# One recurrence order, the last attention's weight products formed early, and buffer alignment in a gated cross-attention stack

**Trace summary.** How to read it: one execution, slowest core, us unless ns; L and a number is a source line. 1 busy time by engine, 2 the same in 40 slices (tenths; PEclk the granted TensorE clock), 3 DMA queues, 4 the chain that set the end, 5 groups by cost and what they waited for, 6 DMA issues and landing times.

```text
span 757.9 us, 9981 instructions
## 1 busy us (share of the span) xinstructions
PE 611.6 (81%) x3345; PEld 441.1 (58%) x3345; DVE 550.4 (73%) x908; ACT 323.6 (43%) x501; POOL 328.4 (43%) x273
## 2 busy tenths in 40 slices
PE   5702898878687999999999999995897474799657
PEld 3401675444466788888888888873454232688425
DVE  6998867898775656466565756549799789935895
ACT  2533543676433333333333433332576274424143
POOL 5731242323223666566656665632234437400163
PEclk9955899999789999999999999996999888989878
DMA  7700000700011533323333342001000000000001
GB/s 262 232 0 1 0 1 5 299 1 1 23 63 49 188 120 138 124 97 135 119 126 118 118 145 97 29 0 56 2 1 1 1 0 1 1 1 1 0 0 56
DMA packets 23896, 49.47 MB, mean 65 GB/s; under 512 B 3139, under 2 KB 13461, under 8 KB 23477
## 3 DMA queue, kind: packets, MB, share of 16 engines
q1 hardware_dynamic: 23860, 49.02, 18.9%
HBM read 47.82 MB, written 1.19 MB: 65 GB/s over the span
## 4 chain that ended last, share of the span: by engine, by line
PE 54%; DVE 22%; ACT 5%; issue 4%; POOL 2%; POOLq 0%; ACTq 0%; DVEq 0%
PE ps L1787 24%; PE ps L1796 11%; DVE EX L1228 3%; DVE MX L1224 3%; DVE LN L1068 2%; PE ps L1655 2%; PE ps L1691 2%; PE ps L1926 2%; PE ps L1642 2%; ACT EX L877 1%; DVE T L1557 1%; PE ps L1582 1%; PE ps L1893 1%; DVE ST L1050 1%; PE ps L1995 1%
## 5 line engine op out<-in xcount | busy, mean ns | idle before, releaser
L710 POOL TENSOR_TENSOR HE<-HE,CE 128x512 f32<-128x512 f32 x64 | 103.4, 1617 | 108.8 <-DVE HE L1340 102.4
L1340 DVE TENSOR_TENSOR HE<-SGE,ps 128x512 f32<-128x512 f32 x68 | 46.4, 682 | 90.9 <-ACT SGE L901 90.8
L901 ACT ACTIVATE SGE<-ps 128x512 f32<-128x512 f32 x68 | 40.8, 600 | 161.2 <-PE ps L1787 161.2
L1787 PE MATMUL ps<-LH,WH 128*128 128x512 f32 x272 | 86.0, 397 | 2.6 <-DVE HE L1340 2.6
L1787 PE MATMUL ps<-LL,WH 128*128 128x512 f32 x272 | 86.1, 397 | 0.0
L1787 PE MATMUL ps<-LH,WL 128*128 128x512 f32 x272 | 85.9, 396 | 0.0
L1346 DVE TENSOR_TENSOR HLE<-HE,HHE 128x512 fp32r<-128x512 f32 x64 | 50.9, 795 | 16.4 <-ACT HHE L908 16.4
L1787 PEld LDWEIGHTS ps<-LH,WH 128*128 128x128 f32 x272 | 51.0, 188 | 15.2 <-issue 3.4
L1582 PE MATMUL ps<-IDENT,LN 128*128 128x128 f32 x128 | 26.3, 368 | 41.0 <-DVE LN L1068 20.7
L1787 PEld LDWEIGHTS ps<-LH,WL 128*128 128x128 f32 x272 | 51.4, 189 | 12.8
L1787 PEld LDWEIGHTS ps<-LL,WH 128*128 128x128 f32 x272 | 51.2, 188 | 12.5
(11 more groups left out here) (312 smaller groups left out, 1399.7 us busy)
## 6 DMA issues: line engine op xcount, KB each, us to landing
CE<-comb SPq DMA_DIRECT2D x32, 512.0 KB, 4.0
RAWE<-in_moe SPq DMA_DIRECT2D x34, 384.0 KB, 4.4
W2F<-in_w SPq DMA_DIRECT2D x1, 3072.0 KB, 12.4
W2S<-in_w SPq DMA_DIRECT2D x8, 384.0 KB, 4.4
RAWGU<-in_wgu SPq DMA_DIRECT2D x1, 1408.0 KB, 6.6
X<-in_x SPq DMA_DIRECT2D x2, 512.0 KB, 4.0
CTXT<-in_ctxT SPq DMA_DIRECT2D x1, 1024.0 KB, 5.7
CTX<-in_ctx SPq DMA_DIRECT2D x1, 1024.0 KB, 9.0
```

Of the source, the lines that this page charges most:

```text
L710: nc.gpsimd.tensor_tensor(HE[:, g], HE[:, g], CE[:, slot, g * NB:(g + 1) * NB], ALU.mult).then_inc(ce_done, 1)
L901: nc.scalar.activation(SGE[:, q], ps[:, 2 * q, :], ACT.Silu).then_inc(silu_done, 1)
L1340: nc.vector.tensor_tensor(HE[:, q], SGE[:, q], ps[:, 2 * q + 1, :], ALU.mult).then_inc(up_done, 1)
L1787: last = nc.tensor.matmul(ps[:, 2 * q + m, :], w[:, slot, (2 * m + k) * P:(2 * m + k + 1) * P], x[:, k, g * NB:(g + 1) * NB], start=n == 0 ...
```

**Old kernel.**

| what | value |
|---|---|
| time, median of 3 (range) | 764.29 us (760.82 to 764.59) |
| profiled execution, its own time / span | 759.61 / 757.9 us |
| mean granted TensorE clock | 0.916 of full speed |
| busy TensorE / VectorE / ScalarE / GpSimd | 611.6 / 550.4 / 323.6 / 328.4 us |
| chain that ended last, share by TensorE / VectorE | 54% / 22% |

**Reference program.**

```python
# layer 0 mixer: k = layernorm(x), v = ctx, per batch and channel, t = 0..127
ww = u + kt
q = jnp.maximum(pp, ww)
e1 = jnp.exp(pp - q)
e2 = jnp.exp(ww - q)
y_t = (e1 * aa + e2 * vt) / (e1 * bb + e2)
ww2 = pp + w
q2 = jnp.maximum(ww2, kt)
e1b = jnp.exp(ww2 - q2)
e2b = jnp.exp(kt - q2)
new_carry = (e1b * aa + e2b * vt, e1b * bb + e2b, q2)
...
# layer 1 mixer: x = x + tanh(g_xattn[1]) * attention(layernorm(x), ctx, ctx), 16 heads
...
# layer 3 mixer: x is layernorm(x), k_cache = v_cache = ctx
q = jnp.einsum('bsd,ed->bse', x, wq)
k_new = jnp.einsum('bsd,ed->bse', x, wk)
v_new = jnp.einsum('bsd,ed->bse', x, wv)
k = jnp.concatenate([k_cache, k_new], axis=1)
v = jnp.concatenate([v_cache, v_new], axis=1)
scale = 1.0 / math.sqrt(q.shape[-1])
scores = jnp.einsum('bqd,bkd->bqk', q, k) * scale
attn = jax.nn.softmax(scores, axis=-1)
out = jnp.einsum('bqk,bkd->bqd', attn, v)
return jnp.einsum('bqd,ed->bqe', out, wo)
```

**Change tried.** The recurrence takes its exponentials from one difference `PP - KP`, runs both chunks' scans before their exponentials' consumers, and leaves GpSimd; its buffers get a chunk axis, and one activation table set is loaded by hand. The copy of `ctx` with the ones column moves to ScalarE and carries the gate. The last mixer's `ctx` keys times `wq`, `ctx` values times `wo`, `wk` times `wq` and `wv` times `wo` are formed in fp32 between the recurrence and the first feed-forward, stored to DRAM in part and loaded back later; its queries, high and low splits, and product with `wo` go. The layer norms ahead of the first feed-forward and of the last mixer are issued in two halves. Buffers of 512 bytes and more a partition start at multiples of 128 bytes.

```diff
+    if size >= 512:
+        at[0] = (at[0] + ALIGN - 1) // ALIGN * ALIGN
...
+    for m, name in enumerate(("wq3", "wk3", "wv3")):
+        load(RAW3[:, m], d[name].rearrange("(k p) n -> p k n", p=P), fold_loaded)
+    load(WO3[:], d["wo3T"].rearrange("(k p) n -> p k n", p=P), fold_loaded)
...
+    sp.wait_ge(fold_evac, KC * 2)
+    sp.dma_start(d["keys3"].rearrange("k p t -> p k t"), MST[:]).then_inc(fold_stored, 16)
+    sp.wait_ge(fold_evac, KC * 2 + PAIRS + 2)
+    sp.dma_start(d["pairs3"].rearrange("m p k n -> p m k n"), PST[:]).then_inc(fold_stored, 16)
     sp.wait_ge(scales_ready, 1)
+    sp.wait_ge(fold_stored, 2 * 16)
...
+    for c in range(KC):
+        load(KK[:, c, :, 0:P], d["keys3"][c].rearrange("p (b t) -> p b t", b=B), fold_back)
+    load(PW[:], d["pairs3"].rearrange("m p k n -> p m k n"), fold_back)
...
-        nc.gpsimd.tensor_tensor(EB2[:, :, 1:SEG], KP[:, k, :, 1:SEG], PP[:, :, 1:SEG], ALU.subtract).then_inc(wkv_arg2, 1)
...
-        nc.gpsimd.tensor_tensor(EV[:, :, 1:SEG], EB2[:, :, 1:SEG], v, ALU.mult).then_inc(wkv_ev, 1)
...
-        nc.gpsimd.tensor_tensor(QM[:], E2[:], v, ALU.mult).then_inc(wkv_n2, 1)
...
-                nc.gpsimd.tensor_copy(V1[:, b, :, 0:DH], CTX[:, b, :].rearrange("p (h e) -> p h e", h=HEADS)).then_inc(v1_ready, 1)
...
+    nc.scalar.preload_act_table_set("natural_log_exp_and_others")
...
+    def state_exps(k):
+        old, new = EB1[:, k, :, 1:SEG], EB2[:, k, :, 1:SEG]
+        act.wait_ge(wkv_old, k + 1)
+        nc.scalar.activation(old, old, ACT.Exp).then_inc(wkv_exp, 1)
+        act.wait_ge(wkv_new, k + 1)
+        nc.scalar.activation(new, new, ACT.Exp, scale=-1.0).then_inc(wkv_exp, 1)
+        nc.scalar.activation(RATIO[:, k], RATIO[:, k], ACT.Exp, bias=NTF[:, k:k + 1]).then_inc(wkv_exp, 1)
+    act.wait_ge(decay_ready, 1)
+    state_exps(0)
+    keys_l2(2)
+    keys_l2(3)
+    state_exps(1)
...
+    def reciprocal_guess(k):
+        guess = EB1[:, k, :, 1:SEG]
         act.wait_ge(wkv_den, k + 1)
...
+        nc.scalar.activation(guess, BB[:, k, :, 0:P], ACT.Ln, bias=ONES[:, 0:1]).then_inc(wkv_guess, 1)
         act.wait_ge(wkv_guess, 2 * k + 1)
...
+        nc.scalar.activation(guess, guess, ACT.Exp, scale=-1.0).then_inc(wkv_guess, 1)
+    def keys_folded(chunks):
+        for i in chunks:
+            c, g = i // 2, i % 2
+            act.wait_ge(fold_psum, i + 1)
+            nc.scalar.activation(MST[:, c, g * NB:(g + 1) * NB], ps[:, 2 + i, :], ACT.Copy).then_inc(fold_evac, 1)
+    act.wait_ge(v1_ready, 2)
+    values_l2(FIRST_HALF)
+    act.wait_ge(ctx_loaded, 16)
+    for j in range(PAIRS):
+        nc.scalar.activation(V1[:, 2 * j:2 * j + 2, :, 0:DH], CTX[:, 2 * j:2 * j + 2, :].rearrange("p b (h e) -> p b h e", h=HEADS),
+                             ACT.Copy, scale=TG[:, 1:2]).then_inc(v1_ready, 1)
+    reciprocal_guess(0)
+    values_l2(SECOND_HALF)
+    keys_folded((0, 1))
+    reciprocal_guess(1)
+    keys_folded((2, 3))
...
+    for j in range(PAIRS):
+        act.wait_ge(fold_psum, KC * 2 + j + 1)
+        nc.scalar.activation(CTX[:, 2 * j:2 * j + 2, :].rearrange("p b c -> p (b c)"), ps[:, V2_BANKS[j], :], ACT.Copy).then_inc(fold_evac, 1)
...
+    def pair_folded(m):
+        act.wait_ge(fold_psum, KC * 2 + PAIRS + m + 1)
+        nc.scalar.activation(PST[:, m].rearrange("p k n -> p (k n)"), ps[:, 4 + m, :], ACT.Copy).then_inc(fold_evac, 1)
+    pair_folded(0)
+    split_hi(1, FIRST_HALF)
+    pair_folded(1)
+    split_hi(1, SECOND_HALF)
+    act.wait_ge(fold_stored, 2 * 16)
...
     for k in range(KC):
-        if k == 0:
-            dve.wait_ge(lnT_done, PAIRS)
-        key = KP[:, k, :, 1:SEG]
-        before, after = PP[:, :, 0:P], PP[:, :, 1:SEG]
-        if k:
-            dve.wait_ge(wkv_arg2, k)
         nc.vector.tensor_tensor_scan(PP[:].rearrange("p b c -> p (b c)"), WS[:, k].rearrange("p b c -> p (b c)"),
                                      KP[:, k].rearrange("p b c -> p (b c)"), 0.0, ALU.add, ALU.max).then_inc(wkv_scan, 1)
         dve.wait_ge(wkv_scan, k + 1)
-        nc.vector.scalar_tensor_tensor(EB1[:, :, 1:SEG], before, NW[:, k:k + 1], after, ALU.add, ALU.subtract).then_inc(wkv_arg, 1)
-        link(nc.vector.scalar_tensor_tensor(QM[:], key, TF[:, k:k + 1], before, ALU.add, ALU.max))
-        nc.vector.tensor_tensor(E1[:], before, QM[:], ALU.subtract).then_inc(wkv_arg, 1)
-        nc.vector.scalar_tensor_tensor(E2[:], key, TF[:, k:k + 1], QM[:], ALU.add, ALU.subtract).then_inc(wkv_arg, 1)
-        dve.wait_ge(wkv_exp, 4 * k + 2)
-        link(nc.vector.tensor_tensor_scan(BB[:].rearrange("p b c -> p (b c)"), EB1[:].rearrange("p b c -> p (b c)"),
-                                          EB2[:].rearrange("p b c -> p (b c)"), 0.0, ALU.mult, ALU.add))
-        dve.wait_ge(wkv_ev, k + 1)
-        link(nc.vector.tensor_tensor_scan(AA[:].rearrange("p b c -> p (b c)"), EB1[:].rearrange("p b c -> p (b c)"),
-                                          EV[:].rearrange("p b c -> p (b c)"), 0.0, ALU.mult, ALU.add))
-        dve.wait_ge(wkv_exp, 4 * k + 4)
-        link(nc.vector.tensor_tensor(BB[:, :, 0:P], BB[:, :, 0:P], E1[:], ALU.mult))
-        dve.wait_ge(wkv_n2, k + 1)
-        nc.vector.tensor_tensor(BB[:, :, 0:P], BB[:, :, 0:P], E2[:], ALU.add).then_inc(wkv_den, 1)
-        link(nc.vector.tensor_tensor(AA[:, :, 0:P], AA[:, :, 0:P], E1[:], ALU.mult))
-        link(nc.vector.tensor_tensor(AA[:, :, 0:P], AA[:, :, 0:P], QM[:], ALU.add))
+        link(nc.vector.tensor_tensor(RATIO[:, k], PP[:, :, 0:P], KP[:, k, :, 1:SEG], ALU.subtract))
+        nc.vector.tensor_scalar(EB1[:, k, :, 1:SEG], RATIO[:, k], NW[:, k:k + 1], 0.0, ALU.add, ALU.min).then_inc(wkv_old, 1)
+        nc.vector.tensor_scalar(EB2[:, k, :, 1:SEG], RATIO[:, k], NW[:, k:k + 1], 0.0, ALU.add, ALU.max).then_inc(wkv_new, 1)
+    def values(k):
+        return CTXT[:, k, :].rearrange("p (b t) -> p b t", b=B)
+    def flat(t, k):
+        return t[:, k].rearrange("p b c -> p (b c)")
+    dve.wait_ge(ctxT_loaded, 16)
+    for k in range(KC):
+        new = EB2[:, k, :, 1:SEG]
+        dve.wait_ge(wkv_exp, 3 * k + 2)
+        link(nc.vector.tensor_tensor_scan(flat(BB, k), flat(EB1, k), flat(EB2, k), 0.0, ALU.mult, ALU.add))
+        link(nc.vector.tensor_tensor(new, new, values(k), ALU.mult))
+        link(nc.vector.tensor_tensor_scan(flat(AA, k), flat(EB1, k), flat(EB2, k), 0.0, ALU.mult, ALU.add))
+        den = BB[:, k, :, 0:P]
+        dve.wait_ge(wkv_exp, 3 * k + 3)
+        nc.vector.scalar_tensor_tensor(den, RATIO[:, k], RATIO_CAP, den, ALU.min, ALU.mult).then_inc(wkv_den, 1)
+    for k in range(KC):
+        num, den, guess = AA[:, k, :, 0:P], BB[:, k, :, 0:P], EB1[:, k, :, 1:SEG]
+        link(nc.vector.scalar_tensor_tensor(num, RATIO[:, k], RATIO_CAP, num, ALU.min, ALU.mult))
+        link(nc.vector.tensor_tensor(num, num, values(k), ALU.add))
         dve.wait_ge(wkv_guess, 2 * k + 2)
-        link(nc.vector.tensor_tensor(BB[:, :, 0:P], BB[:, :, 0:P], E2[:], ALU.mult))
-        link(nc.vector.scalar_tensor_tensor(BB[:, :, 0:P], BB[:, :, 0:P], 2.0, E2[:], ALU.subtract, ALU.mult))
-        nc.vector.scalar_tensor_tensor(KP[:, k, :, 1:SEG], AA[:, :, 0:P], -1.0, BB[:, :, 0:P], ALU.mult, ALU.mult).then_inc(yT_ready, 1)
-        dve.wait_ge(yT_ready, k + 1)
+        link(nc.vector.scalar_tensor_tensor(den, den, 1.0, guess, ALU.add, ALU.mult))
+        link(nc.vector.scalar_tensor_tensor(den, den, 2.0, guess, ALU.subtract, ALU.mult))
+        for h in range(2):
+            half = slice(h * PAIRS, (h + 1) * PAIRS)
+            nc.vector.scalar_tensor_tensor(KP[:, k, half, 1:SEG], AA[:, k, half, 0:P], -1.0, BB[:, k, half, 0:P],
+                                           ALU.mult, ALU.mult).then_inc(yT_ready, 1)
...
+        if b == B - 2:
+            layer_norm(1, halves=(0,))
     last_moments(1)
-    layer_norm(1)
+    layer_norm(1, halves=(1,))
...
-        link(nc.vector.tensor_scalar(RC[:, k, :], RC[:, k, :], TG[:, 1:2], None, ALU.mult))
...
+    pe.wait_ge(fold_loaded, 4 * 16)
+    pe.wait_ge(kv2_ready, KC * 2)
+    for i in range(KC * 2):
+        c, g = i // 2, i % 2
+        for k in range(KC):
+            last = nc.tensor.matmul(ps[:, 2 + i, :], RAW3[:, 0, k, c * P:(c + 1) * P], CTXT[:, k, g * NB:(g + 1) * NB],
+                                    start=k == 0, stop=k == KC - 1)
+        last.then_inc(fold_psum, 1)
     pe.wait_ge(kv2_ready, KC * 2 + PAIRS)
     for b in range(B):
+        for k in range(KC):
+            last = nc.tensor.matmul(ps[:, V2_BANKS[b // 2], (b % 2) * C:(b % 2 + 1) * C], CTXT[:, k, b * P:(b + 1) * P], WO3[:, k, :],
+                                    start=k == 0, stop=k == KC - 1)
+        if b % 2:
+            last.then_inc(fold_psum, 1)
+    pe.wait_ge(fold_evac, KC * 2)
+    for b in range(B):
+        pe.wait_ge(yT_ready, 2 * (KC - 1) + b // PAIRS + 1)
...
+    def fold_pair(m):
+        left, right = ((RAW3[:, 1], RAW3[:, 0]), (RAW3[:, 2], WO3[:]))[m]
+        for c in range(KC):
+            for k in range(KC):
```

(134 more changed lines are left out.)

134 lines of the change are left out of this document (35 added, 99 removed).

**Estimate beforehand.** VectorE was taken to bound the recurrence and TensorE the last mixer. Terms 17 - 1 + 3 + 16 = 35 us, of which 33 were taken: 764.3 - 33 = 731 us, range 717 to 746.

**After the run.** Run time went down by 5.1%.

The changed kernel took 720.78 us (median of 4 runs, 720.67 to 724.44); the kernel before, timed beside it, 762.56 us. The medians are 41.8 us apart. The ratio is 0.9489, with a 95% interval of 0.9456 to 0.9523: 5.1%, or 39 us of 762.56. The prediction was 731 us, in a range of 717 to 746.

The account below looks back on a forecast made before the run.

Parts of the forecast that it names:

- 2 us held back: Total: terms summed to 35 us but 33 was taken, because the last mixer's loop may turn to wait for ScalarE and VectorE.
- a shorter VectorE chain in the recurrence: Recurrence: 55.9 us for two chunks becomes 36.6 us of VectorE, GpSimd no longer competing; with 2 us of waits, 17 us removed.
- Waits in the new recurrence: Recurrence: 2 us of waits charged, each chunk's exponentials hiding behind the other chunk.
- The seam: Behind the recurrence: 3 us charged for weight pairs and ScalarE's store wait, 2 given back for the halved layer norm.
- The halves: Seam behind the recurrence: issuing the layer norm in halves gives back 2 us.
- The weight pairs and their store: Seam behind the recurrence: the two weight pairs and ScalarE's wait for their store cost 3 us.
- Layer 1 attention: Layer 1: sixteen steps of 231 ns leave a VectorE chain, 3 us with their gaps.
- The last mixer: Last mixer, bound by TensorE: projections, low split and earlier half norm, fewer columns and one pipeline step, together 16 us.
- The projections: Last mixer: three projections of three passes (19 us) become two of plain fp32, about 14 us, so 5 us go.
- the earlier start: Last mixer: 3 us more go with the low split and the earlier half norm.
- Alignment: 128-byte buffer alignment: worth nothing, since TensorE's products bound the expert stage and their number stays.
- The way to a slower end: Store, reload and lowered-clock fp32 stall the seam; clock stays low through feed-forward, attention and last loop: 769 us; slower 0.03.

**Why the prediction was right, and which steps were off.**

The change makes the kernel about 42 us faster by the medians (762.6 to 720.8 us) and 39.1 us in the traces, where 33 us were forecast. Three stages carry it: the recurrence (19.8 us in the trace), the last mixer (14.1 us), and the attention of layer 1 (6.9 us). With only the recurrence put back the kernel took 740.1 us, with only the last mixer put back 737.8 us.

The mechanisms of these three were forecast. That the sum came as near as it did is in part luck, since misses cancelled. Against the 33 us, the recurrence gave 2.8 us more, the attention 3.9 more, and stages taken as unchanged 1.1; 2 us held back in case the last loop turned to wait for ScalarE and VectorE were not needed; the last mixer gave 1.9 less, and the seam with the start of the feed-forward behind it 1.8 less.

**Main cause: a shorter VectorE chain in the recurrence, with GpSimd out of its way.** This is 19.8 of the 39.1 us. The step said that the recurrence, 55.9 us from its first scan to its transposes, would need 36.6 us of VectorE, since GpSimd no longer competes and each step runs at its undisturbed price. VectorE took 36.6 us. Before, three vector steps a chunk ran beside a GpSimd product and took 3.48, 3.20 and 4.27 us instead of about 1.25, 1.23 and 2.3: 6.2 us a chunk, 12.4 us in all. With six GpSimd products added beside the new recurrence, for which nobody waited, its end came 12.0 us later, and the kernel took 733.7 us. About 4.4 us come from fewer and cheaper steps (eleven of 1.23 us a chunk became eight and two of 0.75) and 2.1 us from two waits for ScalarE's reciprocal, 0.89 and 1.17 us, which are gone. Another 0.5 us of the 19.8 come from the last step in two halves, since the transposes start on the first. The Trainium skill, page "SBUF — State Buffer", section "SBUF: two separate sides", says that VectorE and GpSimd share one pair of ports under a lock held for the whole instruction, where the VectorE step is in a 2-port mode, or has two SBUF inputs while GpSimd reads SBUF. For the products the trace agrees: steps with one tensor input went from 0.75 to 2.72 us and scans from 2.31 to 4.46, an added 2 us either way and not a common factor. GpSimd's copies of before cost far less: eight of 128x256, 8.79 us of GpSimd, ran beside two-input steps, and the five steps of the first chunk beside them took 6.7 us in all, against 6.1 in the second chunk without copies.

**Waits in the new recurrence: mis-sized.** The forecast charged 2 us; there were none. Run one chunk after the other, the same steps wait 5.3 us for ScalarE's exponentials, and the kernel took 728.0 us. The interleaving hides all of that. Before, ScalarE also loaded a table four times there, 1.28 us each; now none. The Trainium skill, page "ScalarE: Activation LUTs", section "Table sets: the hidden batching unit", says that one set holds both exp and ln; the trace agrees, as both ran after the one load by hand, at 7.43 us, with no other load before 65.28 us.

**The seam: the net was too small, and both of its parts were wrong.** The step charged 3 us for the two weight pairs and their store and gave back 2 for the layer norm in halves, net 1. The seam, from the recurrence's transposes to the first gate product, grew by 1.9 us, and the first feed-forward behind it by 0.9.

The halves cost about 2 us instead of giving them. In the vector rows the first half waits 0.77 us for GpSimd and takes 1.38 us ahead of the last batch's update, and the second half then waits 1.47 us, where before the wait was 0.28 us: 2 us more of waits. With the last mixer of before put back, so with the halves but without early products and stores, the seam took 13.8 us; before the change it took 11.7, at the same granted clock of 0.50. No run undid the halves alone.

The weight pairs and their store cost nothing that can be seen in the seam: it took 13.6 us with them and 13.8 without. But the clock there was 0.58 and 0.94 with them and 0.50 without, so a cost may be hidden by what the clock gave. Behind the seam there is one. ScalarE's table load for the feed-forward came 2.18 us behind the first gate product instead of 0.73, and TensorE waited 1.20 us more. The changed kernel has a wait for the stores ahead of that load; with the last mixer of before put back, which has no such wait, the load came 0.69 us behind. The store itself took 2.8 us from its issue at 61.00 us and so had landed before the load at 65.28 us, and the row names the gate products as what released it. That the added wait is what holds the load back behind them is argued from these rows.

**Layer 1 attention: mis-sized, 3 us forecast and 6.9 found.** The step took 3 us for sixteen vector steps of 231 ns with their gaps; the steps alone are 3.7 us. With only the gate put back in the loop the kernel took 729.5 us, 7 us more when both are held against the kernel before in their own rounds, and the stage 89.0 instead of 78.8 us. TensorE's granted clock fell to 0.83 and later 0.66 there. In all six measured kernels with the gate in the values the stage took 78.8 to 79.5 us, in the two with it in the loop 85.7 and 89.0. So between 3 and 6.5 us of the stage come on top of the steps themselves. The forecast priced a vector step by its own length, and left out that TensorE, waiting on it, lost its upper clock. That it did is shown by the rows; that this accounts for all the rest is argued.

**The last mixer: right in mechanism, 16 us forecast and 14.1 found.** TensorE bounds it, and fewer columns made it shorter. The loop went from 23.8 to 17.4 us to its last layer norm, near the 7 us forecast for 1280 instead of 1792 columns a batch; the pipeline step fewer, taken as 1 us, gave nothing. The projections gave 3.4 us instead of 5, the earlier start 4.7 instead of 3.

**Alignment, taken as worth nothing: right as far as the times can tell.** With 64 bytes the kernel took 724.8 us, a ratio of 0.951 against 0.9489 with overlapping intervals, and the same durations in the large groups of VectorE, ScalarE and GpSimd.

The way to a slower end, a stall at the store and a clock that stays low through the feed-forward and attention, did not come beyond the 1.20 us above: the granted clock over the whole span rose from 0.916 to 0.953. The early products held it at 1.00 from 33 to 49 us, where it was 0.58 without them. That this shortened a later stage is not shown. Without them the first feed-forward took 53.6 us instead of 51.9, but 1.5 us of the difference lie behind the first down product, where the clock dipped to 0.61. With the early products in and one chunk run after the other, it dipped to 0.59 there too, and the feed-forward took 53.4 us.

**What to carry to other kernels.**

On a chain bound by VectorE, count GpSimd's elementwise work beside it as VectorE's time: here each 128x1024 product cost 2 us of the chain, more than one VectorE step of that size (1.23 us). Copies of 128x256 cost little. A stage that grew by some microseconds in a single profile may have done so by the granted clock alone, so look at the clock rows before naming a cause. Form products that depend on inputs alone in a stretch where TensorE waits anyway; here 14.2 us of them were free: the transposes behind them started at 49.5 us with and without them. An update loop that is itself the chain is a poor place for the first half of the next norm, unless the half's wait for another engine is over by then.

**What the runs showed of the hardware.**

- A GpSimd product of 128x1024 in fp32 lengthened the vector step beside it by 1.96 to 2.15 us, whatever the step: a scan, a two-input step, or a one-input step of 0.75 us. Eight GpSimd copies of 128x256 lengthened the five steps beside them by 0.6 us in all.
- A vector step of 0.23 us in a loop, sixteen times, cost 7 us of the kernel's time, with TensorE's granted clock at 0.83 to 0.66 in stretches that had 1.00 without it.
- Two kernels that differ only in where their buffers start differed by 4.3 us in one stage (56.2 against 51.9 us), with a granted clock of 0.67 and 0.64 instead of 1.00. Two others lost 1.5 us in the same stage at a clock of 0.59 and 0.61 for 4 us, behind 4 us in which TensorE was busy for 1.90 us.
- A wait added on ScalarE ahead of a table load went with a load that came 2.18 us behind the first product of its stage instead of 0.7, in all six traces that have the wait.
